# A fused block of gathered products, int4 attention, session MLP and LoRA layer: work moved to GpSimd and ScalarE, statistics of W_base moved to the head, other orders

### What does this kernel compute?

```python
h = einsum('bct,bcd->bdt', x, cond_weights[condition])       # 32 x 64 x 1024, 16 matrices of 64 x 64
# attention: each of the 32 sequences has 64 rows, hidden size 1024, 32 heads, 8 kv heads, HD = 128
q, k, v = ((h @ ((qw - 8) * repeat(scales, 128, axis=0))) for each)   # qw: int32 holding 4-bit values
q, k = q * cos + rotate_half(q) * sin, k * cos + rotate_half(k) * sin
attn = softmax(where(causal, q @ k.T / sqrt(HD), min))       # float32
x = x + (attn @ v) @ ((qw_o - 8) * repeat(scales_o, 128, axis=0))
# then the session layer and the FFN
g = gelu(einsum('bct,bch->bht', x * cmask, W_sess[ids]) + b_sess[ids])
s = (einsum('bht,hs->bst', g, W2) + b2) * tmask
x = x + s @ W_base.T + b_base + 2 * lora(s)                  # router, top 2 of 8 experts, rank 16
```

### What does the change do?

GpSimd gets the low halves of k and q (`rope_split`, five in a step), the low halves of the probabilities (`prob_split`, two) and the second of two shifts by the row maximum (`soft_shift`, one). ScalarE gets the high halves of the probabilities and of one q head, and all conversions of integer weights (`int_piece`, `wo_piece`: 18 in a group). VectorE in turn gets more of the rescales. W_base's statistics run in the head, in 8 pieces of 128x1024 instead of 16 of 128x512. The quanta on TensorE come in another order, `qk_ready`, `rope_hi` and `shifted` become one semaphore for each unit or half, and the small operands of the session layer are made later.

```diff
-WB_STATS = 2 * KT
+WB_STATS = KT
+        wb_stage = [work[:, 2048:3072], work[:, 4608:5632]]
@@ SyncE
-            for t in range(KT):
+            load_wo(0, 0)
+            load_wo(0, 1)
+            sp.wait_ge(S["w_ready"], PIECES)
+            for k in range(WB_STATS):
+                if k >= 2:
+                    sp.wait_ge(S["wb_read"], k - 1)
+                sp.dma_start(wb_stage[k % 2], w_base_t[P * k:P * (k + 1), :]).then_inc(wb_in[k % 2], 16)
+            for t in range(2, KT):
                 load_wo(0, t)
...
-            for k in range(WB_STATS):
-                if k >= 2:
-                    sp.wait_ge(S["wb_read"], k - 1)
-                sp.dma_start(w32[:, k % 2, :], w_base_t[...]).then_inc(wb_in[k % 2], 16)
@@ GpSimd
+            def rope_split(p4, u):
+                gp.wait_ge(rope_hi[u], steps(p4, 1, 1))
+                gp.tensor_tensor(rope_write(u, 1), rope_sum_of(u), rope_write(u, 0), ALU.subtract).then_inc(qk_ready[u], 1)
+            def step(p4, ahead):
+                rope_add(p4, 4)
+                rope_split(p4, 4)
+                soft_shift(p4, 1)
+                prob_split(p4, 0)
+                if ahead:
+                    rope_add(ahead, 0)
+                    rope_split(ahead, 0)
+                prob_split(p4, 1)
+                if ahead:
+                    rope_add(ahead, 1)
+                    rope_split(ahead, 1)
+                    rope_add(ahead, 2)
+                    rope_split(ahead, 2)
+                    rope_add(ahead, 3)
+                    rope_split(ahead, 3)
@@ VectorE, step
-                rope_split(p4, 4)
                 soft_norm(p4, 0)
+                if ahead:
+                    rescale(ahead, 1, 1)
+                    rescale(ahead, 0, 4)
+                if out4:
+                    rescale_out(out4, 3, 0)
                 soft_mask(p4, 1)
+                if ahead:
+                    rescale(ahead, 0, 5)
                 soft_max(p4, 1)
-                prob_high(p4, 0)
-                soft_shift(p4, 1)
+                if ahead:
+                    rescale(ahead, 0, 6)
                 if out4:
                     rescale_out(out4, 3, 2)
-                prob_split(p4, 0)
...
@@ VectorE, all rescales of a step, before and after
-   rescale 3,3  3,5  4,2  4,3                           rescale_out 3,2
+   rescale 0,4  0,5  0,6  1,1  2,1  2,4  3,2  3,3  3,4  4,2   rescale_out 0,0  3,0  3,2  4,2  6,2  7,0
@@ VectorE, head
             for u in range(NU - 1):
                 rope_cos((0, 0), u)
                 rope_sin((0, 0), u)
-                rope_high((0, 0), u)
-                rope_split((0, 0), u)
+                if u in (0, 2, 3):
+                    rope_high((0, 0), u)
+                for k in (2 * u, 2 * u + 1):
+                    dve.wait_ge(wb_in[k % 2], 16 * (k // 2 + 1))
+                    absmax(wbmax[:, k:k + 1], wb_stage[k % 2]).then_inc(S["wb_read"], 1)
@@ VectorE, last group
-                        between = (wo_next, wb_stats(0), wb_stats(YT), finish)[c]
+                        between = (out_scales, nothing, nothing, finish)[c]
@@ ScalarE
+            def int_piece(g, p):
+                u, half = p // 2, p % 2
+                act.wait_ge(int_in[p % 2], 16 * NU * g + 16 * (p // 2 + 1 - NU))
+                act.wait_ge(u_done[u], KT * NC * g + (4 * half + 4 - KT))
+                act.activation(w_int[:, u, 4 * half:4 * half + 4, :].rearrange("p k n -> p (k n)"), int_stage[p % 2],
+                               ACT.Copy, bias=-8.0).then_inc(S["int_ready"], 1)
```

More of the change, by code:

```diff
@@ L161, in build @@
         u_scaled = [sem(f"u_scaled{u}") for u in range(NU)]
+        rope_hi = [sem(f"rope_hi{u}") for u in range(NU)]
+        qk_ready = [sem(f"qk_ready{u}") for u in range(NU)]
+        shifted = [sem("shifted0"), sem("shifted1")]
         o_done = [sem("o_done0"), sem("o_done1")]
@@ L275, in x1_part, with rope_write, rope_sum_of @@
             return x1_tile(k // 2)[:, 512 * (k % 2):512 * (k % 2) + 512]
+        def rope_write(u, part):
+            if u == 0:
+                return kb[:, part, :].rearrange("p (b s) -> p b s", b=CB)
+            return qb[:, (u - 1) // 2, part, :, (u - 1) % 2, :]
+        def rope_sum_of(u):
+            return ra[:, u % 2, :].rearrange("p (b s) -> p b s", b=CB)
         turn_bank = [pj[0], pj[1], ex]
@@ L492, in _, with steps, rope_add @@
                 gp.memset(y[:, CT * c:CT * (c + 1), :], 0.0).then_inc(S["y_zero"], 1)
[L493 to L496, removed]
+            def steps(p4, per_step, more):
+                s, ahead = p4
+                return s * per_step + (per_step * ahead + more)
+            def rope_add(p4, u):
+                gp.wait_ge(S["u_read"], steps(p4, NU, u + 1))
+                gp.tensor_tensor(ra[:, u % 2, :], ra[:, u % 2, :], rb[:, :], ALU.add).then_inc(S["rope_sum"], 1)
@@ new lines, in prob_split @@
+            def prob_split(p4, h):
+                gp.wait_ge(S["probs_hi"], steps(p4, 2, h + 1))
+                gp.tensor_tensor(pp[:, 1, :], sm[:, h, :, :].rearrange("p b s -> p (b s)"), pp[:, 0, :],
+                                  ALU.subtract).then_inc(S["probs_split"], 1)
+            def step(p4, ahead):
[14 more added lines that the diff above has]
+                    rope_split(ahead, 3)
@@ L497, in _ @@
+            rope_add((0, 0), 0)
+            rope_split((0, 0), 0)
+            rope_add((0, 0), 1)
+            rope_split((0, 0), 1)
+            rope_add((0, 0), 2)
+            rope_split((0, 0), 2)
+            rope_add((0, 0), 3)
+            rope_split((0, 0), 3)
+            step((0, 0), (0, 1))
+            with gp.Fori(1, NC * NKV - 1) as s:
+                step((s, 0), (s, 1))
+            step((0, NC * NKV - 1), None)
             over_partitions("stat_wb", 1, T_WB, T_WB + 1, "top_wb")
@@ L700, in rope_cos @@
                 dve.wait_ge(u_done[u], upto(p4, KT, KT))
-                need(dve, S["qk_ready"], upto(p4, NU, max(u - 1, 0)))
+                for slot_user in range(u % 2, NU, 2):
+                    need(dve, qk_ready[slot_user], upto(p4, 1, int(slot_user < u)))
                 dve.scalar_tensor_tensor(out=rope_sum_of(u), in0=src, scalar=ratio[:, last:last + 1], in1=tables(cos_t, CB),
@@ L842, in step @@
                 soft_max(p4, 0)
+                if ahead:
+                    rescale(ahead, 2, 1)
                 soft_shift(p4, 0)
@@ L871, in step @@
                     between("rope", 0)
-                prob_high(p4, 1)
-                prob_split(p4, 1)
+                    rescale(ahead, 2, 4)
+                pt_copy(p4, 0)
                 if ahead:
@@ L907, in step, with out_scales @@
                     between("rope", 3)
+                ctx_lo(p4, 1)
                 if out4:
                     add_out(out4, 7)
+                    between("out", 6)
+                    add_out(out4, 6)
                     between("out", 7)
                 if ahead:
-                    rope_split(ahead, 2)
                     rope_high(ahead, 3)
-                    rope_split(ahead, 3)
                 between("end", 0)
             def group(g, first=False, last=False):
[L919 to L922, removed]
+                def out_scales(what, n):
+                    if what == "rope" and n == 3:
                         out_inverted(g)
@@ L1193, in ctx_hi, with rope_high, prob_high, wo_piece @@
                     act.activation(ctx_dst(p4[1], h, e, 0), ctx_src(e), ACT.Copy, scale=1.0 / P_UP).then_inc(S["ctx_hi"], 1)
-            def step(p4, ahead, out4, more):
+            def rope_high(p4, u):
+                act.wait_ge(S["rope_sum"], upto(p4, NU, u + 1))
+                need(act, S["scores_done"], upto(p4, 2, 0))
+                act.activation(rope_write(u, 0), rope_sum_of(u), ACT.Copy).then_inc(rope_hi[u], 1)
+            def prob_high(p4, h):
+                act.wait_ge(S["probs"], upto(p4, 2, h + 1))
+                need(act, S["tp_done"], upto(p4, 2, h))
+                act.activation(pp[:, 0, :], sm[:, h, :, :].rearrange("p b s -> p (b s)"), ACT.Copy).then_inc(S["probs_hi"], 1)
+            def int_piece(g, p):
[4 more added lines that the diff above has]
+                               ACT.Copy, bias=-8.0).then_inc(S["int_ready"], 1)
+            def wo_piece(g, t):
+                act.wait_ge(wo_in[t % 2], 16 * CT * g + 16 * (t // 2 + 1))
+                need(act, o_done[t % 2], upto((g, -1), CT * REP, REP * (t // 2) + REP))
+                act.activation(w_out[:, :, P * t:P * (t + 1)], wo_stage[t % 2], ACT.Copy, bias=-8.0).then_inc(S["wo_ready"], 1)
+            def step(p4, ahead, out4, more, pieces):
                 v_hi(p4)
+                if out4:
+                    rescale_out(out4, 1, 0)
                 if ahead:
@@ L1200, in step @@
                 if out4:
-                    rescale_out(out4, 0, 0)
-                    rescale_out(out4, 1, 0)
+                    rescale_out(out4, 1, 1)
+                if ahead:
+                    rescale(ahead, 2, 0)
```

(109 more changed lines are left out.)

275 lines of the change are left out of this document (109 added, 166 removed).

### What does the profiler show before the change?

How to read it: one execution, slowest core, us unless ns; L and a number is a source line. 1 busy time by engine, 2 the same in 40 slices (tenths; PEclk the granted TensorE clock), 3 DMA queues, 4 the chain that set the end, 5 groups by cost and what they waited for, 6 DMA issues and landing times.

```text
span 2102.0 us, 38872 instructions
## 1 busy us (share of the span) xinstructions
PE 1774.0 (84%) x14306; PEld 945.3 (45%) x14306; DVE 1669.7 (79%) x2675; ACT 1314.9 (63%) x2204; POOL 285.4 (14%) x210
## 2 busy tenths in 40 slices
PE   4789889988998998899889989988909877779999
PEld 3444444444444454444444444544404445555444
DVE  6589989998999899889989988998909966994222
ACT  2557777867776777778677767777707633980000
POOL 0311111111111111111111111111101100330000
PEclk8799999999999999999999999999959988999999
DMA  6210101020001101110200021011211112111111
GB/s 196 69 41 2 55 18 42 6 66 22 22 21 51 43 1 52 22 42 2 71 18 25 22 51 42 2 31 41 52 31 50 61 46 95 42 42 41 41 41 50
DMA packets 119216, 87.68 MB, mean 42 GB/s; under 512 B 13532, under 2 KB 108132, under 8 KB 119012
## 3 DMA queue, kind: packets, MB, share of 16 engines
q1 hardware_dynamic: 118372, 84.83, 13.6%
q10 hardware_dynamic: 640, 0.13, 0.0%
HBM read 76.55 MB, written 8.39 MB: 40 GB/s over the span
## 4 chain that ended last, share of the span: by engine, by line
PE 46%; DVE 27%; issue 12%; DMA 5%; SPq 4%; ACT 4%; DVEq 1%; POOL 0%; ACTq 0%
PE pj L1396 6%; PE pj L1398 5%; DVE y L789 4%; PE cx L1715 4%; PE sa L1462 4%; PE sbk L1462 4%; PE sbk L1464 4%; PE sa L1464 3%; DMA work<-sv_d 3%; DVE work L714 3%; DVE work L712 3%; PE tp L1422 2%; DVE work L702 2%; PE ex L1715 2%; PE sa L1715 2%
## 5 line engine op out<-in xcount | busy, mean ns | idle before, releaser
L1166 ACT ACTIVATE pj<-pj,ratio 128x512 f32<-128x512 f32 x772 | 508.1, 670 | 204.5 <-PE pj L1398 200.3
L1396 PE MATMUL pj<-hid,wts 128*128 128x512 f16 x1024 | 398.6, 389 | 54.7 <-DVE work L714 20.1
L496 POOL TENSOR_TENSOR work<-work 128x512 f32<-128x512 f32 x160 | 229.0, 1431 | 1355.6 <-DVE work L714 1355.6
L1398 PE MATMUL pj<-hid,wts 128*128 128x512 f16 x1024 | 395.4, 386 | 0.0
L1175 ACT ACTIVATE sbk<-sbk,wts 128x512 f32<-128x512 f32 x384 | 256.5, 668 | 163.1 <-PE sbk L1464 140.6
L1175 ACT ACTIVATE sa<-sa,wts 128x512 f32<-128x512 f32 x353 | 235.6, 667 | 78.9 <-PE sa L1464 78.7
L1396 PEld LDWEIGHTS pj<-hid,wts 128*128 128x128 f16 x1024 | 100.8, 98 | 245.1 <-ACT pj L1166 90.1
L1408 PEld LDWEIGHTS tp<-wts,hid 128*128 128x128 f16 x3072 | 182.3, 98 | 30.2
L1408 PE MATMUL tp<-wts,hid 128*128 128x128 f16 x3072 | 192.4, 219 | 0.0
L1462 PE MATMUL sa<-cb,wts 128*128 128x512 f16 x256 | 101.4, 396 | 87.6 <-DVE y L789 85.9
L1166 ACT ACTIVATE ex<-ex,ratio 128x512 f32<-128x512 f32 x224 | 151.6, 677 | 12.4 <-PE ex L1398 11.5
(11 more groups left out here) (241 smaller groups left out, 3348.9 us busy)
## 6 DMA issues: line engine op xcount, KB each, us to landing
wts<-qo_d SPq DMA_DIRECT2D x64, 256.0 KB, 3.0
y<-x_d SPq DMA_DIRECT2D x7, 2048.0 KB, 7.8
wts<-qq_d SPq DMA_DIRECT2D x35, 256.0 KB, 2.9
work<-wb_d SPq DMA_DIRECT2D x32, 256.0 KB, 2.7
int_even<-qq_d SPq DMA_DIRECT2D x29, 256.0 KB, 2.8
out_d<-y SPq DMA_DIRECT2D x12, 512.0 KB, 2.6
work<-qv_d SPq DMA_DIRECT2D x16, 256.0 KB, 6.9
work<-sv_d SPq DMA_DIRECT2D x16, 256.0 KB, 9.1
```

The source lines that it names most:

```text
L496: gp.tensor_tensor(ra[:, u % 2, :], ra[:, u % 2, :], rb[:, :], ALU.add).then_inc(S["rope_sum"], 1)
L1166: act.activation(unit_bank[u][:, :], unit_bank[u][:, :], ACT.Copy, scale=ratio[:, KT * u + j:KT * u + j + 1]).then_inc(u_scaled[u], 1)
L1396: mm(bank[:, :], w_int[:, u, j, :], hid[:, 0, j, CH * c:CH * (c + 1)], start=j == 0, stop=False, skip_group_check=True)
L1398: mm(bank[:, :], w_int[:, u, j, :], hid[:, 1, j, CH * c:CH * (c + 1)], start=False, stop=True, skip_group_check=True).then_inc(u_done[u], 1)
```

### How fast was the old version?

| what | value |
|---|---|
| median of 3 runs | 2103.05 us (2101.41 to 2103.34) |
| profiled execution, its own time | 2103.89 us |
| span of its trace | 2102.0 us |
| busy over the span | PE 1774.0, DVE 1669.7, ACT 1314.9, POOL 285.4 us |
| 1000 to 1200 us (four steps): busy | PE 178.77, DVE 180.96, ACT 151.61, POOL 30.25 us |
| the same, granted TensorE clock | 0.97 |
| 60 to 120 us: busy | PE 44.30, DVE 33.39, ACT 34.77 us |
| chain that ended last | PE 46%, DVE 27%, issue 12%, DMA 5%, SPq 4%, ACT 4% |

### What happened to the run time?

Run time went down by 6.0%.

| | before | after |
|---|---|---|
| median | 2102.36 us (2101.41 to 2103.34, 4 runs) | 1975.19 us (1972.22 to 1984.41, 4 runs) |
| ratio | | 0.9403, 95% interval 0.937 to 0.9435 |
| profiled execution, own time | 2103.89 us | 1973.31 us |
| span of its trace | 2102.0 us | 1971.5 us |
| busy over the span: PE, DVE, ACT, POOL | 1774.0, 1669.7, 1314.9, 285.4 us | 1724.2, 1602.4, 1234.9, 550.5 us |

What follows compares the result with a forecast made beforehand. It took the last group's queue hole and the steady steps, with TensorE and VectorE near their limit, as deciding. 2103 - 48 (hole) - 5 (passes) + 8 (head) - 32 (steps) = 2026 us, range 1985 to 2062 us.

Steps and rivals of the forecast that it cites:

- the steady steps: Steps of 50 us: VectorE 2.6 us lighter, contention and handoffs taking over half; 1 us a step kept, 32 us in all.
- The direction: Whole kernel: faster by over 0.2%, chance 0.93; within 0.2%, 0.01; slower by over 0.2%, 0.06.
- the hole in the last group: Last group: VectorE waits for W_base behind session-weight loads on SyncE's queue; statistics in the head save about 48 us.
- The rest of the last group: Last group, chunks 1 and 2: some 5 us of the 16 passes go.
- The head: Kernel start: 8 passes and their loads, partly under VectorE's wait for TensorE, charged at 8 us.
- The discount: Steady step: SBUF contention with GpSimd and longer handoffs eat over half of VectorE's 2.6 us, leaving 1 us.
- The four steps of 50 us: Steady step: taken as 50 us long, with PE 44.7 and DVE 45.2 us of them busy.
- VectorE near its limit: Steady step: PE and DVE both near their limit; TensorE waits mostly for VectorE's sums and rescales.
- The way to the other side: Steady steps: GpSimd's low halves of k and q come late, TensorE waits, +2.5 us a step, 80 us, giving 2138 us.

### Why was the prediction wrong, and what the time was?

The forecast was 2026 us, in the range 1985 to 2062. Measured were 1975.2 us against 2102.4, 127 us faster. The spans of the two traces differ by 130.5 us where the forecast had 77, and about 37 of the 54 us between lie in the steady steps.

**The direction, and the hole in the last group (forecast -48 us): right.** VectorE stood 48.8 us waiting for the first piece of W_base while SyncE issued 32 small loads of session weights. With those loads put between the pieces (and their loop written out), the step that held the wait fell from 99.0 to 48.9 us and the kernel took 2051.2 us against 2109.6 for the kernel before beside it, ratio 0.9732. In the changed kernel the same 32 loads still take 47.2 us of issuing, and nobody waits behind them.

**The rest of the last group (forecast -5 us): too small.** The last three steps together fell by 68.3 us. 50.1 of them are the hole, by the run just told, and 6.6 are the ordinary gain of three steps. About 11.6 us remain for the 16 passes over W_base and the small scales that left them. They weren't tried apart. With the moves made in the old orders and the passes left in the last group, its last two steps took 92.3 us, against 100.7 before and 86.7 after, so part of that price goes with VectorE's load.

**The head (forecast +8 us): it cost nothing that shows.** The steady steps began 1.9 us earlier, at 141.3 us by a cut at one VectorE instruction, but in a kernel with the old head and only the session loads in other places they began at 141.3 us too, so this is scatter. The eight passes took 9.5 us of VectorE, waited 0.8 us for their loads, and lay where the rotary products waited 9.8 us for TensorE anyway.

**The steady steps (forecast -32 us): this is the step that failed.** The prediction worked out that VectorE gets 2.6 us lighter a step, and then let contention with GpSimd and longer handoffs eat more than half, to keep 1 us a step. The first part was nearly right: by the durations in the two traces VectorE lost operations worth 11.1 us a step and gained rescales worth 8.2, 2.9 us less. The discount behind it was the error. New holdups beside GpSimd took 0.8 us a step of VectorE's time, in small operations on scales (one of 128x14 elements takes 1.27 us where it took 0.16), and in the changed kernel's trace TensorE doesn't wait for GpSimd. VectorE's busy time fell by 2.1 us a step and the step by 2.2, or 62 us in the 28 steps that have no hole.

The 1.64 us of a low half beside a GpSimd sum, from which the discount was argued, was itself a cost of the kernel before. There conversions took 1.50 instead of 0.42 us, low halves of probabilities 1.64 instead of 0.68 and some low halves of q 1.20, 2.3 us a step in all. The change takes just these operations off VectorE, and what it gains instead, rescales in PSUM, keeps its 0.75 us beside GpSimd. The durations from which the 2.6 us were added up held these holdups already. At undisturbed times the trade is almost even (8.6 us out, 8.3 us in), so the vanished holdups less the new ones, 1.5 us a step, are most of the relief.

Two smaller readings were off. The four steps of 50 us were a stretch of 200 us that holds 4.1 steps of 48.5 us, with VectorE 43.9 us busy in each. And GpSimd came to 15.5 us a step instead of 19, as a low half takes 1.16 us there and an undisturbed sum 1.27, not 1.44 us each.

What a holdup costs was tried directly. With the integer conversions back on VectorE where GpSimd's sum runs, the changed kernel took 2036.5 us and 48.42 us a step. With the same conversions a few instructions earlier, clear of the sum, it took 1991.5 us and 47.01 us a step. Their place in VectorE's order changed with it.

**VectorE near its limit: right near the changed kernel, and not one for one.** Three runs that put work back on VectorE in the new orders lie so:

| kernel | VectorE busy in a step | step |
|---|---|---|
| changed | 41.8 us | 46.31 us |
| conversions on VectorE, clear of GpSimd | 43.3 us | 47.01 us |
| conversions on VectorE, beside GpSimd | 45.0 us | 48.42 us |
| low halves on VectorE | 46.0 us | 49.37 us |

The first us costs 0.5 us of step, the last one 1.0. It is no pure curve of VectorE's load, as the conversions came from ScalarE and the low halves from GpSimd, which got lighter by them. Downward it flattens: with all the moves but the old orders and the old split of the rescales, VectorE was at 35.2 us, ScalarE at 39.3, and the step at 46.89, only 1.6 us under the 48.52 of before. The new orders with the rescales given back to VectorE made the other 0.6 us. Which of the two did it was not tried apart.

**The way to the other side (handoffs too late, +2.5 us a step): didn't happen.** TensorE waits for no low half of GpSimd in the changed kernel's trace. With every low half of k and q done twice on GpSimd, each about 1.2 us later, the step grew by 0.98 us and the kernel to 1997.1 us. TensorE then waited for GpSimd 0.3 us a step, and VectorE was held up 0.7 us a step more, so the mechanism exists but is small.

**The main cause, outright:** of the 130.5 us between the traces, 50 are the end of the wait behind SyncE's small loads (the step that held it fell by 50.1 us when only those loads were put elsewhere). Some 68 more are 2.2 us in each of the 31 other steps, of which the moves off VectorE alone gave 1.6 us, and the new orders with the rescales given back to VectorE 0.6. Nearly 12 are the work that left the last group. How the moves work is less surely shown than that they do: the vanished holdups, net of new ones, are 1.5 us a step, and at the 0.8 us of step for each us that the pair of runs on the conversions gave they would be 1.2 us, as an estimate. TensorE's granted clock rose with it: in the 28 steps that have no hole 68 us were at 1.2 GHz before and 41 after. Eight fewer such stretches, at the 1.2 to 2.3 us by which a step with one was longer than the same step without, make 10 to 18 of the 62 us, as an estimate. What raised the clock stays open.

The Trainium skill, "SBUF — State Buffer", section "Who interferes with whom", says that a VectorE instruction with two SBUF inputs contends with a GpSimd one that reads SBUF, that casts and `tensor_scalar` in a 2-port mode do so too, and that one with at most one SBUF input outside those modes doesn't. The trace agrees: 1.64 us beside a sum for a low half, which has two SBUF inputs, 1.50 us for a conversion (`tensor_scalar`), and an unchanged 0.75 us for rescales in PSUM. The Trainium skill, "Perfetto Trace Analysis", section "Optimizing Scalar/DVE Operations", warns that moving work between GpSimd and VectorE might not help because they share a port. Here it did help, and the measurement decides: 3.1 us a step for seven low halves.

### What carries over to other kernels?

Before charging a change for contention, look for contention already in the durations of the rows: a group whose mean is well above its shortest instruction may be held up, and the other engine's timeline tells whether it is. Moving such instructions can give the difference back, here 45 us for the same instructions in other places. Then look for holdups that the change brings, down to the smallest operations: 126 of them took 33.5 us before and 55.9 after. A load of one engine is worth its full time only near that engine's limit; relief of 8.6 us bought 1.6 where others took over the waits. Data that an engine waits for should not be queued behind many small loads: 32 of 32 KB each held SyncE for 47 us here.

### What did the runs show of the hardware?

- A VectorE conversion of 128x512 int32 to f16 in SBUF took 0.42 us alone and 1.50 us when a GpSimd sum had begun. A product of 128x14 took 0.16 us alone and 1.27 us beside a GpSimd operation, so a small operation can lose more than a large one. A rescale in PSUM took 0.75 us either way. GpSimd's sum took 1.27 us undisturbed and 1.50 when a conversion was under way as it started, so either side can be the one held up.
- A subtraction of 128x512 with f16 output took 0.68 us on VectorE and 1.16 us on GpSimd; the same conversion took 0.42 us on VectorE and a mean of 0.625 on ScalarE, from both buffers.
- Small loads of 32 KB whose address comes from a register took about 1.5 us each of SyncE's issuing (32 in 47.21 us, loop and address included), while 512 KB of W_base landed 4.2 us after their issue. The queue was bound by the number of loads.
